# One transformer block on one core: the last step of both layer norms moves from GpSimd to ScalarE, and the engines' orders are new

## The diff under test

The last step of a layer norm becomes one ScalarE activation per tile, `Identity` with a per-row scale (the inverse root) and a per-row bias; GpSimd makes the bias, minus the mean times the inverse root, in two more small operations inside the root step, with one more wait. The bias reuses the buffer of the variance. The steps `xn1` and `xn2` move from GpSimd's list (and `xn1.0` from VectorE's) to ScalarE's. Three gate steps of pair 0 (`g.0.0`, `g.0.1`, `g.0.2`) stand ahead of `sh.0` in TensorE's list, and all four lists and the banks are ordered anew; the list holds 48 `warm` steps where it held 58. One wait of `hT` is now for TensorE's write of `v` and not for its reader.

```diff
     "POOL":
-        "const.0 const.1 const.2 wqklo.0 rs1.0 const.3 xn1.1 hTlo.0 rs1.1 wl.0 hTlo.1 wl.1 xn1.2 xn1.3 wl.2 hTlo.2 "
-        "rs1.2 wl.3 wl.4 xn1.4 wl.5 wl.6 mk.0.0 mk.0.1 wl.7 wl.8 rs1.3 sel.0 mk.0.2 mk.0.3 wl.9 wl.10 mk.1.0 xn1.5 "
-        "hTlo.3 mk.1.1 wl.11 rs2.0 xn2.0 mk.1.2 mk.1.3 h2lo.0 xn1.6 hTlo.4 mk.2.0 mk.2.1 rs2.1 xn2.1 h2lo.1 mk.2.2 "
-        "mk.2.3 xwlo.0.0 mk.3.0 hTlo.5 xn1.7 hl.0.0 mk.3.1 hl.0.1 hl.0.2 xwlo.0.1 hl.0.3 hl.0.4 gp.0.0 rs2.2 mk.3.2 "
...
+        "const.0 const.1 const.2 wqklo.0 rs1.0 const.3 wl.0 hTlo.0 hTlo.1 sel.0 rs1.1 wl.1 rs1.2 wl.2 wl.3 wl.4 "
+        "hTlo.2 wl.5 rs1.3 wl.6 wl.7 mk.0.0 mk.0.1 wl.8 wl.9 mk.0.2 mk.0.3 wl.10 wl.11 mk.1.0 mk.1.1 hTlo.3 rs2.0 "
+        "mk.1.2 mk.1.3 h2lo.0 mk.2.0 mk.2.1 hTlo.4 rs2.1 mk.2.2 h2lo.1 mk.2.3 xwlo.0.0 hTlo.5 hl.0.0 hl.0.1 hl.0.2 "
+        "xwlo.0.1 hl.0.3 gp.0.0 hl.0.4 hl.0.5 rs2.2 hl.0.6 mk.3.0 hl.0.7 xwlo.0.2 h2lo.2 mk.3.1 hl.0.8 hl.0.9 hl.0.10 "
+        "mk.3.2 hl.0.11 mk.3.3 xwlo.0.3 mk.4.0 hTlo.6 mk.4.1 hl.0.12 hl.0.13 rs2.3 mk.4.2 mk.4.3 h2lo.3 gp.0.1 "
...
     "ACT":
-        "idbf.0 cexp.0 wqkhi.0 wc.0 wc.1 wc.2 hT.0 wc.3 hThi.0 vev.0 hT.1 hThi.1 qkhi.0 ev.0.0 qkhi.1 hT.2 ev.0.1 "
-        "hThi.2 wc.4 wc.5 ev.1.0 ev.1.1 qkhi.2 wc.6 px.0.0 px.0.1 px.0.2 px.0.3 wc.7 wc.8 wge.0.0 px.0.4 px.0.5 "
-        "px.0.6 px.0.7 wc.9 ev.2.0 ev.2.1 wc.10 wge.0.1 vev.1 px.1.0 px.1.1 hT.3 wc.11 hThi.3 aTe.0 px.1.2 px.1.3 "
-        "qkhi.3 wge.1.0 px.1.4 px.1.5 px.1.6 px.1.7 h2e.0 ev.3.0 h2hi.0 ev.3.1 wge.1.1 vev.2 hT.4 hThi.4 px.2.0 aTe.1 "
...
+        "idbf.0 cexp.0 wqkhi.0 wc.0 xn1.0 xn1.1 wc.1 wc.2 hT.0 hT.1 hThi.0 wc.3 vev.0 hThi.1 qkhi.0 xn1.2 xn1.3 wc.4 "
+        "ev.0.0 xn1.4 qkhi.1 hT.2 ev.0.1 hThi.2 wc.5 ev.1.0 ev.1.1 wc.6 qkhi.2 wc.7 px.0.0 px.0.1 px.0.2 px.0.3 wc.8 "
+        "wc.9 wge.0.0 px.0.4 px.0.5 px.0.6 px.0.7 wc.10 ev.2.0 ev.2.1 wge.0.1 wc.11 px.1.0 px.1.1 vev.1 hT.3 px.1.2 "
+        "aTe.0 px.1.3 xn1.5 hThi.3 wge.1.0 px.1.4 px.1.5 qkhi.3 px.1.6 xn2.0 px.1.7 h2e.0 h2hi.0 ev.3.0 ev.3.1 "
+        "wge.1.1 vev.2 hT.4 xn1.6 px.2.0 aTe.1 px.2.1 px.2.2 px.2.3 hThi.4 xn2.1 wge.2.0 qkhi.4 px.2.4 px.2.5 h2e.1 "
...
     "PE":
-        "gw.0@0 cT.0@1 md.0@7 me.0@6 warm.0@0 warm.1@0 warm.2@0 xnT.0@7 warm.3@0 warm.4@0 v.0@0 warm.5@1 warm.6@1 "
-        "xnT.1@7 qk.0@6 warm.7@0 warm.8@0 warm.9@0 warm.10@0 gb.0@2 sp.0@04 warm.11@6 qk.1@7 xnT.2@6 sc.0.0@02 "
-        "sc.0.1@46 sc.0.2@02 sp.1@46 qk.2@0 pk.0.0@1 sc.0.3@24 warm.12@6 warm.13@6 warm.14@6 warm.15@6 warm.16@6 "
-        "ex.0.0@16 warm.17@3 warm.18@3 warm.19@3 warm.20@3 ex.0.1@13 pk.0.1@5 warm.21@0 warm.22@0 sc.1.0@06 sc.1.1@24 "
-        "wg.0.0@0 sc.1.2@16 pk.1.0@0 warm.23@3 warm.24@3 ex.0.2@13 warm.25@5 warm.26@5 warm.27@5 warm.28@5 ex.0.3@05 "
-        "warm.29@2 warm.30@2 warm.31@2 warm.32@2 sc.1.3@02 sp.2@46 wg.0.1@0 pk.1.1@1 v.1@2 ex.1.0@35 bk.0@0 xnT.3@7 "
-        "warm.33@2 ex.1.1@24 aT.0@6 warm.34@0 warm.35@0 warm.36@0 warm.37@0 sc.2.0@06 wo.0@2 qk.3@3 sc.2.1@04 "
-        "wg.1.0@6 warm.38@2 warm.39@2 warm.40@2 ex.1.2@02 warm.41@6 warm.42@6 ex.1.3@46 pk.2.0@0 h2T.0@1 warm.43@2 "
-        "warm.44@2 sp.3@24 warm.45@0 warm.46@0 sc.2.2@06 wg.1.1@2 sc.2.3@03 bk.1@5 v.2@7 xnT.4@2 ex.2.0@03 warm.47@7 "
-        "aT.1@2 pk.2.1@7 warm.48@5 ex.2.1@05 wo.1@2 warm.49@7 qk.4@7 sc.3.0@02 warm.50@4 warm.51@4 warm.52@4 wg.2.0@4 "
-        "sc.3.1@05 h2T.1@7 warm.53@2 warm.54@2 warm.55@2 lg.0@7 ex.2.2@02 pk.3.0@4 warm.56@5 warm.57@5 ex.2.3@05 "
-        "sc.3.2@02 sc.3.3@46 sh.0@0 g.0.0@1 wg.2.1@2 bc.0.0@0 ex.3.0@35 v.3@7 bk.2@1 pk.3.1@0 xnT.5@3 sp.4@46 u.0.0@1 "
...
+        "gw.0@0 cT.0@1 md.0@7 me.0@6 warm.0@0 warm.1@0 warm.2@0 xnT.0@7 xnT.1@5 warm.3@0 v.0@4 warm.4@0 warm.5@0 "
+        "warm.6@0 warm.7@0 warm.8@0 qk.0@0 warm.9@1 warm.10@1 warm.11@1 gb.0@2 sp.0@46 xnT.2@1 qk.1@0 sc.0.0@24 "
+        "sp.1@06 warm.12@2 warm.13@2 sc.0.1@24 qk.2@0 warm.14@1 sc.0.2@16 warm.15@3 pk.0.0@3 warm.16@4 warm.17@4 "
+        "sc.0.3@14 warm.18@0 warm.19@0 warm.20@0 warm.21@0 warm.22@0 warm.23@0 sc.1.0@06 warm.24@2 warm.25@2 "
+        "ex.0.0@24 ex.0.1@02 pk.0.1@6 warm.26@4 sc.1.1@04 sc.1.2@26 wg.0.0@0 warm.27@1 ex.0.2@13 pk.1.0@5 warm.28@0 "
+        "warm.29@0 ex.0.3@06 warm.30@2 sc.1.3@24 warm.31@0 warm.32@0 sp.2@06 wg.0.1@2 pk.1.1@3 ex.1.0@04 v.1@2 bk.0@6 "
+        "xnT.3@3 warm.33@0 ex.1.1@04 aT.0@2 warm.34@6 warm.35@6 warm.36@6 sc.2.0@06 sc.2.1@24 wg.1.0@0 wo.0@1 "
+        "ex.1.2@26 qk.3@0 pk.2.0@1 ex.1.3@24 sc.2.2@16 h2T.0@3 warm.37@0 warm.38@0 warm.39@0 sp.3@02 wg.1.1@4 "
+        "sc.2.3@05 v.2@7 bk.1@2 xnT.4@4 warm.40@0 ex.2.0@05 warm.41@7 aT.1@7 pk.2.1@4 ex.2.1@02 wo.1@7 warm.42@4 "
+        "warm.43@4 warm.44@4 sc.3.0@46 sc.3.1@02 wg.2.0@4 qk.4@5 ex.2.2@06 h2T.1@4 pk.3.0@2 warm.45@3 warm.46@3 "
+        "warm.47@3 ex.2.3@02 lg.0@7 sp.4@04 g.0.0@6 g.0.1@7 wg.2.1@3 g.0.2@2 sh.0@0 bk.2@4 v.3@1 bc.0.0@0 sc.3.2@26 "
+        "sc.3.3@04 xnT.5@2 aT.2@3 u.0.0@6 u.0.1@7 u.0.2@3 bc.0.1@0 g.0.3@1 pk.3.1@2 u.0.3@4 bc.0.4@0 d.0.0@7 qk.5@5 "
+        "g.0.4@6 u.0.4@0 g.0.5@1 sc.4.0@24 wo.2@6 d.0.1 u.0.5@0 d.0.2 d.0.3 sc.4.1@13 d.0.4 g.0.6@0 sc.4.2@15 "
...
     "DVE":
-        "spr.0 st1.0 cs.0 gwe.0 ones.0 cTe.0 xn1.0 mde.0 mee.0 st1.1 gbc.0 gac.0 qklo.0 st1.2 st1.3 fold.0 qklo.1 "
...
+        "spr.0 st1.0 cs.0 gwe.0 ones.0 cTe.0 mde.0 mee.0 st1.1 gbc.0 gac.0 st1.2 qklo.0 st1.3 fold.0 qklo.1 mx.0.0 "
+        "mx.0.1 mx.0.2 mx.0.3 mxc.0.0 mx.0.4 qklo.2 mx.0.5 mx.0.6 qm.0.0 mx.0.7 mx.1.0 mx.1.1 mxc.0.1 qm.0.1 mx.1.2 "
...
@@ -216,6 +216,7 @@
         mv = sb("mv", [P, 2, NBATCH * TILES, 2])
         veps = sb("veps", [P, 2, NBATCH * TILES])
         rstd = sb("rstd", [P, 2, NBATCH * TILES])
+        off = veps
         minus_half = sb("minus_half", [P, PTILES])
         xn1 = sb("xn1", [P, 2, TILES, D])
         xn2 = sb("xn2", [P, 2, TILES, D])
@@ -339,7 +340,7 @@
         veps_ready = sem("veps_ready")
         var1_ready = sem("var1_ready")
         rstd1_ready = sem("rstd1_ready")
-        xn1_first = sem("xn1_first")
+        root_step = sem("root_step")
         xn1_ready = sem("xn1_ready")
         hT_hi_ready = sem("hT_hi_ready")
         hT_lo_ready = sem("hT_lo_ready")
@@ -456,20 +457,17 @@
             def left(out, value, hi):
                 return nc.gpsimd.tensor_tensor(out, value, hi.bitcast(fp32), ALU.subtract)
 
-            def normalise(xn, k, b, ready):
-                for i in range(TILES):
-                    t = b * TILES + i
-                    ins = nc.gpsimd.tensor_scalar(xn[:, b % 2, i, :], x_sb[:, b * TILES + i, :], mv[:, k, t, 0:1],
-                                                  rstd[:, k, t:t + 1], ALU.subtract, ALU.mult)
-                ins.then_inc(ready, 1)
-
             roots = [0]
 
             def inverse_root(k, t):
                 roots[0] += 1
+                nc.gpsimd.tensor_scalar(mv[:, k, t, 0], mv[:, k, t, 0], -1.0, None, ALU.mult)
                 nc.gpsimd.tensor_scalar(veps[:, k, t], mv[:, k, t, 1], LN_EPS, None, ALU.add).then_inc(veps_ready, 1)
                 pool.wait_ge(veps_ready, roots[0])
-                return nc.gpsimd.tensor_tensor(rstd[:, k, t], veps[:, k, t], minus_half[:, 0:t.stop - t.start], ALU.pow)
+                nc.gpsimd.tensor_tensor(rstd[:, k, t], veps[:, k, t], minus_half[:, 0:t.stop - t.start], ALU.pow
+                                        ).then_inc(root_step, 1)
+                pool.wait_ge(root_step, roots[0])
+                return nc.gpsimd.tensor_tensor(off[:, k, t], mv[:, k, t, 0], rstd[:, k, t], ALU.mult)
 
             def consts_of_setup():
                 nc.gpsimd.memset(ident[:], 0.0).then_inc(ident_step, 1)
@@ -528,11 +526,6 @@
                     pool.wait_ge(var1_ready, b + 1)
                     t = slice(b * PTILES, (b + 1) * PTILES)
                     inverse_root(0, t).then_inc(rstd1_ready, 1)
-                elif kind == "xn1":
-                    pool.wait_ge(rstd1_ready, b // 2 + 1)
-                    if b >= 2:
-                        emptied(pool, "xnT", b - 2)
-                    normalise(xn1, 0, b, xn1_ready)
                 elif kind == "hTlo":
                     pool.wait_ge(hT_hi_ready, b + 1)
                     left(hT_lo[:, b % 2, :], hT[:, b % 2, :], hT_hi[:, b % 2, :]).then_inc(hT_lo_ready, 1)
@@ -546,11 +539,6 @@
                 elif kind == "rs2":
                     pool.wait_ge(var2_ready, b + 1)
                     inverse_root(1, tiles(b)).then_inc(rstd2_ready, 1)
-                elif kind == "xn2":
-                    pool.wait_ge(rstd2_ready, b + 1)
-                    if b >= 2:
-                        emptied(pool, "h2T", b - 2)
-                    normalise(xn2, 1, b, xn2_ready)
                 elif kind == "h2lo":
                     pool.wait_ge(h2_hi_ready, b + 1)
                     left(h2_lo[:, tokens(b)], h2T[:, tokens(b)], h2_hi[:, tokens(b)]).then_inc(h2_lo_ready, 1)
@@ -585,6 +573,13 @@
             def copied(out, in_):
                 return nc.scalar.activation(out, in_, ACT.Copy)
 
```

(30 more changed lines are left out.)

## The computation

```python
# x: 8 batches x 256 tokens x 128 channels; mod from silu(c) @ wmod
h = _layernorm(x) * (1 + ca) + sa                  # first layer norm
x = x + ga * attention(h, Wqvk, Wo)                # 16 heads, causal
h = _layernorm(x) * (1 + cb) + sb                  # second layer norm
x = x + gb * ffn(h, gate_w, w1, w2, w3)            # 4 open experts, top 2, hidden width 704

def _layernorm(x, axis=-1, eps=1e-05):
    m = jnp.mean(x, axis=axis, keepdims=True)
    v = jnp.var(x, axis=axis, keepdims=True)
    return (x - m) / jnp.sqrt(v + eps)
```

## The kernel as it stood

| | before |
|---|---|
| time, median of 3 (lowest to highest) | 364.8 us (362.68 to 366.1) |
| the profiled execution's own time | 364.47 us |
| its span | 362.7 us |
| TensorE busy (matmul) | 337.8 us, 93% |
| VectorE, ScalarE, GpSimd busy | 249.0, 222.6, 255.9 us |
| TensorE busy in 0-9, 9-20, 20-32, 32-50 us | 2.31, 9.53, 8.68, 16.11 us |
| TensorE busy in 50-70, 70-100 us | 19.26, 26.20 us |
| TensorE busy in 100-300, 300-340, 340-362.7 us | 199.06, 38.86, 17.84 us |
| granted clock of TensorE, mean | 0.992 |
| chain that ended last | TensorE 77%, GpSimd 9%, VectorE 7% |

### Its profile

The page is one execution under the profiler, slowest core; times in us unless marked ns, Lnnn a source line. Parts: engine busy times, 40 slices in busy tenths (PEclk is TensorE's granted clock), DMA queues, the critical chain, the costliest instruction groups (busy, mean ns, idle before and its releaser), DMA issues.

```text
span 362.7 us, 7045 instructions
## 1 busy us (share of the span) xinstructions
PE 337.8 (93%) x2536; PEld 249.8 (69%) x2536; DVE 249.0 (69%) x492; ACT 222.6 (61%) x376; POOL 255.9 (71%) x251
## 2 busy tenths in 40 slices
PE   2869889996999999999999999999999999999994
PEld 2556566663776867777677767776887876778872
DVE  5886636668487846689696667864779566667562
ACT  2657495742966489764566676667466666466651
POOL 8999978452668496583657594797578678577772
PEclk9999999998999999999999999999999999999998
DMA  8234200000000000000010000000000000100000
GB/s 241 106 93 145 86 3 2 2 0 2 2 1 2 2 1 2 0 2 0 3 32 0 2 1 2 2 1 3 26 5 0 2 0 0 32 1 0 0 2 29
DMA packets 9353, 7.53 MB, mean 21 GB/s; under 512 B 988, under 2 KB 8168, under 8 KB 9320
## 3 DMA queue, kind: packets, MB, share of 16 engines
q1 hardware_dynamic: 9152, 6.69, 6.2%
q10 hardware_dynamic: 168, 0.40, 0.3%
HBM read 6.04 MB, written 1.05 MB: 20 GB/s over the span
## 4 chain that ended last, share of the span: by engine, by line
PE 77%; POOL 9%; DVE 7%; issue 2%; ACT 2%; DMA 1%; POOLq 0%; SPq 0%; DVEq 0%; ACTq 0%
PE ps L715 17%; PE ps L717 15%; PE ps L716 15%; PE ps L866 4%; PE ps L850 3%; PE ps L822 3%; PE ps L827 3%; POOL w_lo L457 3%; PE ps L742 2%; PE ps L727 2%; PE ps L870 2%; PE ps L880 2%; POOL xn L462 2%; PE ps L925 2%; PE ps L839 2%
## 5 line engine op out<-in xcount | busy, mean ns | idle before, releaser
L457 POOL TENSOR_TENSOR hid_lo<-work,hid_hi 128x512 fp32r<-128x512 f32 x88 | 112.8, 1293 | 41.2 <-ACT hid_hi L586 40.6
L1168 DVE SCALAR_TENSOR_TENSOR work<-work,ps 128x512 f32<-128x512 f32 x88 | 59.7, 684 | 32.2 <-ACT work L695 32.0
L695 ACT ACTIVATE work<-ps 128x512 f32<-128x512 f32 x88 | 52.3, 598 | 42.8 <-PE ps L717 41.2
L1108 DVE TENSOR_REDUCE blockmax<-ps 128x6 f32<-128x768 f32 x64 | 58.2, 951 | 20.6 <-PE ps L827 20.6
L586 ACT ACTIVATE hid_hi<-work 128x512 fp32r<-128x512 f32 x88 | 55.1, 631 | 25.7 <-DVE work L1179 18.6
L1179 DVE TENSOR_TENSOR work<-work,ps 128x512 f32<-128x512 f32 x88 | 59.6, 685 | 13.9 <-PE ps L717 8.5
L650 ACT ACTIVATE probs<-ps 128x768 f32<-128x768 f32 x64 | 48.6, 813 | 7.4 <-PE ps L850 7.1
L543 POOL TENSOR_SCALAR_AFFINE_SELECT probs<-probs 128x1024 f32<-128x1024 f32 x32 | 35.3, 1106 | 13.6 <-ACT probs L650 13.2
L715 PE MATMUL ps<-h_hi,w_hi 128*128 128x512 f32 x96 | 39.5, 412 | 0.0
L457 POOL TENSOR_TENSOR xw_lo<-work,xw_hi 128x512 fp32r<-128x512 f32 x16 | 20.7, 1294 | 26.4 <-ACT xw_hi L586 26.4
L715 PE MATMUL ps<-hid_hi,w_hi 128*128 128x512 f32 x88 | 37.4, 425 | 1.4 <-POOL hid_lo L457 1.4
(11 more groups left out here) (157 smaller groups left out, 640.2 us busy)
## 6 DMA issues: line engine op xcount, KB each, us to landing
work<-in_L_ffn_w_dram SPq DMA_DIRECT2D x8, 320.0 KB, 3.0
work<-in_L_ffn_w_dram SPq DMA_DIRECT2D x4, 352.0 KB, 4.2
out_dram<-x_sb SPq DMA_DIRECT2D x4, 256.0 KB, 2.3
x_sb<-in_L_attn_h_dram SPq DMA_DIRECT2D x1, 768.0 KB, 6.6
oT<-in_L_wmod_dram ACTq DMA_DIRECT2D x1, 384.0 KB, 4.6
x_sb<-in_L_attn_h_dram SPq DMA_DIRECT2D x1, 256.0 KB, 2.8
work<-in_L_ffn_w_dram SPq DMA_DIRECT2D x8, 32.0 KB, 2.9
wqvk_sb<-in_L_attn_Wqvk_dram SPq DMA_DIRECT2D x1, 192.0 KB, 4.6
```

Of the source, the lines that this page charges most:

```text
L457: return nc.gpsimd.tensor_tensor(out, value, hi.bitcast(fp32), ALU.subtract)
L695: nc.scalar.activation(ring[:, at % RING, :], src, ACT.Tanh, scale=0.5).then_inc(tanh_done, 1)
L1108: nc.vector.reduce_max(blockmax[:, 2 * u:2 * u + 2, :], heads_of(src)[:, :, 0:CAUSAL].rearrange("p h (n t) -> p h n t", t=P), AX.X).then_i ...
L1168: nc.vector.scalar_tensor_tensor(out=slot, in0=slot, scalar=1.0, in1=banks_of(("g", p, n)), op0=ALU.add, op1=ALU.mult).then_inc(read[place ...
```

## Measured

Change in run time: +0.36%.

The changed kernel takes 365.76 us (median of 20; 364.0 to 368.34) against 364.34 us (median of 20; 362.68 to 366.61) for the kernel before. The ratio is 1.0036, with an interval of 1.0019 to 1.0054: it is no faster, and slower by a little. 358.8 us was forecast, and the range, 353.5 to 364.5, does not hold the time.

The account below looks back on a forecast made before the run. TensorE was taken as the bound, busy 337.8 of 362.7 us. Gains of 3.5, 2.3 and 1.5 us sum to 7.3; less 1.3 for new waits, 6.0 us off gives 358.8 us, range 353.5 to 364.5.

Parts of the forecast that it names:

- ten filler products: TensorE, first 100 us: ten of 58 filler products go, at 0.35 us each, for 3.5 us off.
- a wait for the routing shares: TensorE: the 2.3 us the share transposes wait on VectorE disappear, with three gate steps put in front of them.
- a wait for normalised tiles: TensorE: of the 2.0 us it waits for normalised tiles, 1.5 us was taken as gain.
- new waits: Reshuffled middle, where almost nothing can be gained: 1.3 us given back for new small waits.
- early waits that "only change their names": Rival: TensorE's early waits persist and half of ScalarE's added 10 us reaches it; near 369 us; slower by over 1%: 0.10.
- GpSimd's place in the chain: GpSimd carries the chain until 36 us; moving 6.4 us of normalise steps brings later weight cuts and second-batch masks 3 us earlier.
- ScalarE's load: ScalarE: 32 normalise tiles at 0.31 us each put 10 us more on it.
- The danger named: ScalarE's added steps, between tanh steps and hidden-unit cuts feeding a saturated TensorE, could let half of 10 us reach TensorE.

## Afterwards

### Why the prediction was wrong

**The main cause.** The forecast took 6 us off the kernel, to 358.8 us, all of it TensorE time of the first 100 us: 3.5 us for ten filler products, 2.3 us for a wait for the routing shares, 1.5 us of a wait for normalised tiles, less 1.3 us for new waits. It took each for time that comes off the end. The whole change measured 365.76 us, 1.0036 (1.0019 to 1.0054) of the kernel before. Tested by itself in the kernel before, none of the three parts made it faster: with ten fillers less 1.0008 (0.9977 to 1.004), with three gate steps ahead of the shares 1.003 (1.0004 to 1.0056), with the norms on ScalarE alone, in good places of its list, 1.0039 (1.0008 to 1.0071). So none of that time set the pace. As the traces read, it stands where TensorE must wait anyway, for scores to pass through VectorE's maxima and ScalarE's exponentials and for VectorE's choice of shares; what is saved ahead of such a join is waited for at the join. The prediction had this as its rival, early waits that "only change their names", and gave it, together with half of ScalarE's added work reaching TensorE, 369 us.

**Ten filler products, 3.5 us: the step that failed most plainly.** It took the busy time of fillers, 0.35 us each, for time that comes off the end. With ten of them taken out of the kernel before, TensorE was busy 0.9 us less between 30 and 50 us (17.21 for 18.11, at a granted clock of 0.91 for 1.00), had done the same useful work at every time, within 0.3 us, and the kernel took 364.52 against 364.41 us. In the changed kernel even the fillers' busy time fell only by 0.5 us, since one took 507 ns for 449.

**The share wait, 2.3 us: it disappears, as forecast, and pays nothing by itself.** With the three gate steps ahead of the shares in the kernel before, the wait of 2.3 us gave way to waits of 1.09, 0.33 and 1.69 us just behind it, two of them for maxima on VectorE. The choice of shares ends at 85.8 us in the kernel before and four maxima follow it at once for 3.54 us; TensorE's next attention products wait for those. With the gates and their work on VectorE in between, and the last score step behind the gates, they come later: the last maximum ends at 92.1 us and not at 89.2. A lead of 1.9 us of useful work at 90 us was gone at 100. The Trainium skill, "Perfetto Trace Analysis", section "Optimization Strategy", says to find a gap's blocker and then to "determine how to make those dependencies start sooner, or complete faster". This trace agrees: the gap was filled, the blocker was not made earlier (the choice of shares ends at 85.6 us there, for 85.8), and the time was 1.003 of before. In the changed kernel the wait goes too, and there a lead does follow: between 80 and 100 us that kernel gains about 4.5 us of useful work, and the granted clock is 1.00 in both halves where the kernel before, behind its wait, has 0.86 and 0.97. This lead is lost further on, as told below.

**The wait for normalised tiles, 1.5 us: the size was about right, the worth was not.** It fell from 2.0 to 0.9 us in the changed kernel, and to 1.1 us with the norms moved alone, in good places; that kernel took 366.06 against 364.41 us.

**GpSimd's place in the chain.** The prediction saw GpSimd carry the chain until 36 us and took 6.4 us of normalise steps off it: the first mask would hardly move, the weight cuts after it and the second batch's masks would come some 3 us earlier. Of this the last weight cut came true (53.04 for 56.17 us). The first mask came 4.4 us *later* (40.34 for 35.95 us), after GpSimd had stood for 4.19 us with nothing to do but wait for ScalarE's exponentials; ScalarE had itself stood 5.81 us for TensorE's scores. The second batch's masks came 2.8 us later (54.54 for 51.75 us). In the chain GpSimd went from 9% to 4% and ScalarE from 2% to 9%. Under the old orders, with the steps well placed, the masks did come sooner (33.76 us for the first), and TensorE was 1.1 us of work ahead at 55 us; at 80 us this was gone. The share of the chain that stood on GpSimd was no gain to be had, since the engines around it were as late.

**ScalarE's load.** A normalise tile was priced at 0.31 us, from a plain copy of that size, which has no per-row scale and bias; it took 0.48 us. The 10 us forecast for all 32 were nevertheless what ScalarE's busy time grew by (222.6 to 232.6), by luck: 32 records of 485 ns are 15.5 us, and they overlap with one another and with their neighbours. The danger named, that these steps reach TensorE through ScalarE's list, was real: with the steps in the lists of before, the kernel took 371.61 us (1.0215), TensorE standing 2.96 us where ScalarE had stood 2.88 us ahead of a normalise step. Four steps moved to other places brought that to 1.0039. In the changed kernel ScalarE still stands ahead of that same step, even longer, with the same cut of queries and keys behind it:

```profile
78.72 0.88 ACT L579 ACTIVATE xn<-x_sb,veps,rstd 128x128 f32<-128x128 f32 x2 [3.28 <-POOL veps L470]
```

There TensorE has other work at that time and waits 0.54 us behind it (up to 80.13 us). The new orders keep the stand and hide it.

**The 1.3 us given back for waits in the middle was too small.** Between 100 and 340 us TensorE stands idle for 4.9 us in the changed kernel and for 2.1 in the kernel before: 2.8 us more, about twice the term. Counted by useful matmuls (fillers left out, each worth the time to the next start where nothing waits; good to one or two us), the changed kernel is 3.9 us of work ahead at 120 us, more than half of the gain forecast, won between 80 and 100 us, where the wait for the shares goes as forecast. At 156 us 0.4 us is left, and from 280 us on it is 1.6 us behind. One loss is plain: attention of batch 3 comes later (its router scores at 147.97 for 137.28 us), so the second choice of shares ends just ahead of its use and TensorE waits 1.74 us for it, up to 155.44 us, a wait that the kernel before does not have. Putting other work ahead of that use moved the wait, into 1.61 and 0.68 us, and the kernel took 367.57 us (1.0074), no less than the changed kernel. With the shares put back in front of the three gate steps in TensorE's list of the changed kernel the time is 371.35 us (1.0176). That does not price the gates' place alone, since ScalarE's list, left as it was, copied the shares only at 95.82 us (for 88.81) behind its own work on the gates: the lists of several engines have to be moved together.

**What stays open.** Where the last 0.4% goes is read from the trace and not shown; neither is what each of the new orders and banks does by itself. TensorE waits 1.22 us, up to 277.76 us, for a hidden unit's low part, right behind VectorE's third choice of shares (270.3 to 275.1 us), and this was not changed in a run:

```profile
277.76 0.50 PE L720 MATMUL ps<-hid_hi,w_hi 128*128 128x512 f32 x1 [1.22 <-POOL hid_lo L458]
```

With the norms moved alone, in good places, the profiled execution lost nothing by the trace, while the median of its executions was 0.4% up; the two fastest of the ten have a mean granted clock of 0.999, the other eight of 0.976 to 0.995. That the rival "the late fast pace of TensorE in the first 21 us costs the time" is wrong, two runs show: two fillers less made the pace late in the kernel before at 0.9975 of its time, and three fillers more made it early in the changed kernel at 1.0035.

### What to carry to other kernels

Before a filler or a wait on the busiest engine is counted as gain, ask what the step behind it needs: if that comes from another engine that is just as late, the time only changes its name. A gain early in a list has to be followed to the end, join by join; here 1.1, 1.9 and 3.9 us of lead were won in three kernels and were gone, or down to 0.4 us, 10 to 36 us later. When work moves to another engine, its place in that engine's list can matter more than its cost: the same steps were worth 371.61 us in one set of places and 366.06 us in another.

### What was unexpected in the hardware

Place in a list: the same sixteen normalise steps, four of them one to three entries off, were 371.61 or 366.06 us. ScalarE stood 2.88 us ahead of one of them, and the cut of keys and queries behind it started only after it, at 76.43 us; with that step two entries further on, the cut started at 73.02 us. The Trainium skill, "TensorE: Matmul & The Clock Gate", section "Architectural detail: the array is 16× 32×32, not 1× 128×128", states that ScalarE and VectorE take their queue strictly in order; the trace agrees.

The clock in the middle: where the changed kernel had its gates behind the shares, TensorE was busy only 5.60 of 10 us between 80 and 90 us, and the granted clock was 0.86 there and 0.80 in the next 10 us, in which the engine was busy for 9.54 us. In the changed kernel itself it was 1.00 in both. A mean below 1.00 is a stretch partly at the lower level, 1.2 GHz. TensorE had waited 3.41 us up to 88.28 us. That the fall comes from the idle time, and what it adds to the 371.35 us, no run here isolates. A wait alone does not decide it: one of 2.29 us up to 86.69 us in the kernel before is followed by a fall (a granted clock of 0.86 between 80 and 90 us and of 0.97 in the next 10), and one of 2.29 us up to 87.17 us in the kernel with the norms moved alone, in good places, by none (1.00 in both).
